# Copies of the driven inputs into the states' banks: one group at a time in place of two

**Profiler page.** How to read it: one execution, slowest core, us unless ns; L and a number is a source line. 1 busy time by engine, 2 the same in 40 slices (tenths; PEclk the granted TensorE clock), 3 DMA queues, 4 the chain that set the end, 5 groups by cost and what they waited for, 6 DMA issues and landing times. The chain is left out here.

```text
span 1698.2 us, 21684 instructions
## 1 busy us (share of the span) xinstructions
PE 1363.4 (80%) x7361; PEld 781.5 (46%) x7405; DVE 1030.5 (61%) x1499; ACT 817.5 (48%) x1130; POOL 588.5 (35%) x463
## 2 busy tenths in 40 slices
PE   4267587987887888774898988989719999999997
PEld 2022132243223324454434344333218888888886
DVE  2378995988698898227462733622655545555446
ACT  3557557745773653212485764867512222222221
POOL 3277776668575655020000000000023323233233
PEclk8676577999898799896999998999859999999998
DMA  4143432433243332000000000000033222321121
GB/s 167 51 141 105 157 131 80 133 122 113 81 147 113 116 123 76 0 20 1 2 1 2 2 3 3 2 2 1 5 103 111 63 89 91 90 84 61 60 63 56
DMA packets 67341, 117.55 MB, mean 69 GB/s; under 512 B 7585, under 2 KB 17057, under 8 KB 67233
## 3 DMA queue, kind: packets, MB, share of 16 engines
q1 hardware_dynamic: 67232, 116.19, 20.8%
HBM read 109.61 MB, written 6.55 MB: 68 GB/s over the span
## 5 line engine op out<-in xcount | busy, mean ns | idle before, releaser
L1061 ACT ACTIVATE probs<-banks 128x1024 f32<-128x1024 f32 (+3 forms) x320 | 268.8, 894 | 130.1 <-PE banks L1407 78.3
L225 POOL TENSOR_TENSOR h<-h,c_rep 128x1024 f32<-128x1024 f32 x128 | 302.3, 2361 | 65.2 <-DVE h L541 57.5
L541 DVE TENSOR_TENSOR_SCAN h<-decay,h_last,banks 128x512 f32<-128x512 f32 x256 | 324.6, 1268 | 0.0
L305 ACT ACTIVATE decay<-decay,a_rep 128x512 f32<-128x512 f32 x256 | 177.6, 717 | 123.6 <-DMA decay<-step_sizes 123.0
L531 DVE TENSOR_TENSOR banks<-banks,b_rep 128x512 f32<-128x512 f32 x256 | 173.7, 679 | 97.1 <-PE banks L701 96.9
L1615 POOL TENSOR_TENSOR h_lo<-e_hid,h_hi 128x512 fp32r<-128x512 f32 x96 | 124.1, 1292 | 283.8 <-ACT h_hi L1639 283.8
L1631 ACT ACTIVATE silu<-banks 128x512 f32<-128x512 f32 x96 | 57.5, 599 | 311.7 <-PE banks L1748 311.7
L1667 DVE TENSOR_TENSOR gu<-silu,banks 128x512 f32<-128x512 f32 x96 | 66.0, 687 | 188.5 <-PE banks L1748 187.4
L1404 PE MATMUL banks<-qT,kT 128*128 128x512 bf16 (+3 forms) x596 | 156.2, 355 | 18.2 <-ACT probs L1061 13.2
L701 PE MATMUL banks<-du_hi,pick 32*128 32x512 f32 x256 | 75.0, 588 | 109.8 <-DVE h L541 87.9
L1748 PE MATMUL banks<-xT_hi,gu_hi 128*128 128x512 f32 x384 | 152.5, 397 | 6.1 <-DVE x_tok L1718 6.1
(11 more groups left out here) (236 smaller groups left out, 2376.1 us busy)
## 6 DMA issues: line engine op xcount, KB each, us to landing
decay<-step_sizes SPq DMA_DIRECT2D x256, 256.0 KB
c_ring<-routing_weights SPq DMA_DIRECT2D x64, 192.0 KB, 2.8
c_ring<-routing_weights SPq DMA_DIRECT2D x64, 128.0 KB, 2.9
gu_raw<-in_gu_wT_dram SPq DMA_DIRECT2D x8, 768.0 KB, 4.6
step_sizes<-v SPq DMA_DIRECT2D x4, 1024.0 KB, 4.9
c_ring<-routing_weights SPq DMA_DIRECT2D x64, 64.0 KB, 2.4
down_raw<-in_down_wT_dram SPq DMA_DIRECT2D x8, 384.0 KB, 5.3
x_tok<-in_x_dram SPq DMA_DIRECT2D x4, 512.0 KB, 7.7
```

Of the source, the lines that this page charges most:

```text
L225: pool.tensor_tensor(h[:, Q % HELD, j:j + 2, :], h[:, Q % HELD, j:j + 2, :], c_rep[:, c % 2:c % 2 + 1, :].broadcast_to([P, 2, CHUNK]), ALU ...
L305: act.activation(decay[:, K % DECAYS, :], decay[:, K % DECAYS, :], ACT.Exp, scale=a_rep[:, column(K)]).then_inc(s_exp, 1)
L541: dve.tensor_tensor_scan(h[:, Q % HELD, j, :], decay[:, K % DECAYS, :], banks[:, U + K % 4, :], h_last[:, column(K)], ALU.mult, ALU.add).t ...
L1061: act.activation(probs[:, u % RING, 2 * hp:2 * hp + 2, off:], banks[:, 2 * (w % 2):2 * (w % 2) + 2, off:], ACT.Exp).then_inc(s_exp, 1)
```

**Starting point.**

| what | us |
|---|---|
| median of three runs | 1699.93 (1695.59 to 1704.85) |
| the profiled execution's own time | 1700.04 |
| its span in the trace | 1698.2 |
| first to last fill (start) | 80.3 to 671.1 |
| VectorE's waits for a fill, ahead of the multiply by B | 96.9 in 38 waits |
| TensorE's waits for a scan, ahead of a fill | 225.0 in 129 waits (weight loads and products counted apart) |
| TensorE busy, whole span | 1363.4 (80%) |
| VectorE busy, whole span | 1030.5 (61%) |

**Reference program.**

```python
def step(h, inp):
    dt_t, B_t, C_t, u_t = inp
    dA = jnp.exp(dt_t[..., None] * A)
    h = dA * h + (dt_t * u_t)[..., None] * B_t[:, None, :]
    y_t = jnp.sum(h * C_t[:, None, :], axis=-1) + D_param * u_t
    return (h, y_t)
_, ys = jax.lax.scan(step, h0, (dt, B_p, C_p, xc))   # along the tokens
```

**Patch.**

`fill` takes one group instead of two: its high part, then its low part, both on the same 32 rows of the array. It signals after each group. It is called in every turn, three groups ahead, in place of every second turn, two and three groups ahead. It waits for the scan that read the bank last, so every turn now has such a wait. The waits of those who count the fills are adapted.

```diff
--- before.py
+++ after.py
@@ -234,7 +234,7 @@
                 def rest_of_du(S):
                     pool.wait_ge(s_uhi, S + 1)
                     if S >= 2:
-                        pool.wait_ge(s_uf, PER_SLICE // 2 * (S - 1))
+                        pool.wait_ge(s_uf, PER_SLICE * (S - 1))
                     pool.tensor_tensor(du_lo[:, S % 2, :], v[:, S % EK, :], du_hi[:, S % 2, :].bitcast(F32), ALU.subtract).then_inc(s_ulo, 1)
 
                 def add_tap(k, e, tap):
@@ -394,7 +394,7 @@
                 def round_du(S):
                     act.wait_ge(s_du, S + 1)
                     if S >= 2:
-                        act.wait_ge(s_uf, PER_SLICE // 2 * (S - 1))
+                        act.wait_ge(s_uf, PER_SLICE * (S - 1))
                     act.activation(du_hi[:, S % 2, :], v[:, S % EK, :], ACT.Copy).then_inc(s_uhi, 1)
 
                 def z_gate(c, e):
@@ -525,7 +525,7 @@
 
                 def drive(K):
                     c = K // GROUPS_A
-                    dve.wait_ge(s_uf, K // 2 + 1)
+                    dve.wait_ge(s_uf, K + 1)
                     if K % GROUPS_A == 0:
                         dve.wait_ge(s_B, c + 1)
                     dve.tensor_tensor(banks[:, U + K % 4, :], banks[:, U + K % 4, :], b_rep[:, c % 2, :], ALU.mult).then_inc(s_drive, 1)
@@ -687,19 +687,16 @@
 
             @block.tensor
             def _(pe):
-                def fill(q):
-
-                    K = 2 * q
+                def fill(K):
+
                     s, i, j = K // PER_SLICE % 2, K % PER_SLICE // 4, K % 4
                     if K % PER_SLICE == 0:
                         pe.wait_ge(s_ulo, K // PER_SLICE + 1)
-                    if q >= 2:
-                        pe.wait_ge(s_scan, K - 2)
-                    for part in range(2):
-                        for a in range(2):
-                            rows = slice(32 * (j + a), 32 * (j + a) + 32)
-                            m = pe.matmul(banks[:, U + (K + a) % 4, :], pick[rows, i, :], (du_hi, du_lo)[part][rows, s, :], start=part == 0, stop=part == 1)
-                    m.then_inc(s_uf, 1)
+                    if K >= 4:
+                        pe.wait_ge(s_scan, K - 3)
+                    rows = slice(32 * j, 32 * j + 32)
+                    pe.matmul(banks[:, U + K % 4, :], pick[rows, i, :], du_hi[rows, s, :], start=True, stop=False)
+                    pe.matmul(banks[:, U + K % 4, :], pick[rows, i, :], du_lo[rows, s, :], start=False, stop=True).then_inc(s_uf, 1)
 
                 def sum_states(Q):
                     S, i = Q // 4, Q % 4
@@ -779,7 +776,8 @@
                 pe.wait_ge(s_C, 1)
                 spread(2, PRE)
                 pe.wait_ge(s_arep, 2)
-                fill(0)
+                for K in range(3):
+                    fill(K)
                 pe.wait_ge(s_load, 16 * len(late_loads))
 
                 def turn(c):
@@ -787,8 +785,8 @@
                     k = c - 1
                     for u in range(64):
                         K = c * 64 + u
-                        if u % 2 == 0 and K + 2 < ALL:
-                            fill(K // 2 + 1)
+                        if K + 3 < ALL:
+                            fill(K + 3)
                         if u % 4 == 0 and K // 4 >= 2:
                             sum_states(K // 4 - 2)
                         if pre:
```

**Predicted.** The prediction took the state-space stage as bound by VectorE, except in stretches where TensorE comes late. A cost of 24 us minus a gain of 12 made it about 12 us slower: 1712 us, range 1685 to 1745.

**Outcome.** The kernel now needs 2.2% more time.

The changed kernel takes 1736.95 us (median of four runs, 1734.72 to 1740.50) against 1699.55 us for the kernel before: ratio 1.0222, 95% interval 1.0195 to 1.0249. It is slower by 37 us. The profiled execution's span went from 1698.2 to 1732.9 us, and the last fill from 671.1 to 705.0 us, so nearly all of it was lost in the state-space stage.

What follows compares the result with a forecast made beforehand.

Steps and rivals of the forecast that it cites:

- Direction and mechanism: State-space stage: slower by over 0.5% (chance 0.50); a pair's high halves shared one step, lone copies need 0.66 us twice.
- the size of the cost: TensorE in the state-space stage: 0.66 us more a pair, about 84 us in all, partly hidden, 24 us on the path.
- full stretch of 40 us: State-space stretch with TensorE late and busy 37.22 or 35.91 us; about ten pairs add 6.6 us, overflowing by 2.5 to 4.
- The gain: State-space stage: even groups' copies one turn earlier let VectorE work off one group more; at most about 27 us, counted 12.
- later work in odd turns: TensorE also waits for a scan in odd turns and starts other work later; lowers the gain from about 27 to 12.

**Why the prediction was right in direction and too small.**

The main cause of the 37 us is that copies on 32 rows of the array no longer run side by side, and this acts in two ways together. Each copy takes TensorE twice as long, 0.66 us a group against 0.33, and TensorE runs longer at 1.2 in place of 2.4 GHz: 108 us of the second and third of the four chunks against 69. By an estimate, the 128 groups of these two chunks ask for 42 us more of TensorE (128 x 0.33), and the lower clock loses some 20 us of its work (half of 39); of these 62 us, 24 showed in the time of the two chunks. Taking away either one took away most of the loss. With the same rhythm and as much TensorE time a group (0.69 us), but products over all 128 rows, the clock stayed at 0.97 to 0.98 in these chunks and the kernel took 1693.18 us in place of 1736.95. With only the high half copied, on 32 rows (0.42 us a group), the clock was nearly as low as in the changed kernel (96 us at 1.2 GHz), and the kernel took 1705.09 us.

- **Direction and mechanism.** The prediction said slower, 1712 us, because two groups on different rows of the array had shared one step and lone copies cannot. That held, and so did its 0.66 us for a lone group (0.65 at full clock, 303.02 to 303.67 us). The Trainium skill (TensorE: Matmul & The Clock Gate, Part 3) says that small products on different row groups run concurrently in the array. The trace agrees: in the kernel before, two 32-row products took one step of 0.34 us, as long as a single 33-row product; put on the same rows, a pair of groups took 1.11 us in place of 0.66.
- **The step that failed: the size of the cost.** It put 24 us on the path, from 6.6 us of extra copies in each full stretch of 40 us that overflow by 2.5 to 4 us, with the clock of such stretches taken as it was before. Measured alone, in the old rhythm with both groups of a pair on the same rows, the loss of the side-by-side copies cost 52 us (1753.24 against 1701.0), though a pair there took 1.11 us and not 1.32. The term for a falling clock was missing: in the changed kernel four ordinary products took 3.78 us in place of 1.98 right after a run of lone copies, a group's copy took 1.15 us in place of 0.65, and one wait of VectorE for a copy reached 5.99 us.
- **The longer copies** cost little where the clock holds and much where it is low. Over 128 rows a third product, 0.23 us a group, raised the time from 1683.63 to 1693.18 us; on 32 rows the low half, 0.24 us a group, raised it from 1705.09 to 1736.95 us, with the time at 1.2 GHz in the two chunks going from 96 to 108 us.
- **The gain** was put at 12 us net of later work in odd turns, and a gain is there. The first chunk became 3.4 us shorter, and the changed kernel is 16 us faster than the one with the old rhythm and both groups on the same rows, although its copies are longer (1.32 against 1.11 us a pair). The added waits for a scan did not make it slow: TensorE's waits for a scan ahead of a copy fell from 225 to 149 us.
- **What stays open.** The products over 128 rows held the clock better than the kernel before did as well (16 against 69 us at 1.2 GHz in the two chunks). So no run has the longer copies at just the clock of the kernel before, and how the 37 us divide between the two effects is known by the estimate alone. These products also do away with changes between 32 and 128 rows at a copy, which was not tried by itself; so it is not shown whether the few rows or the changes keep the clock low. They add up four groups' inputs and served for timing only.

**What to carry to other kernels.**

When small products are taken out of a side-by-side arrangement, count more than their own steps: look at the granted clock of the stretches they stand in, since a lower clock slows every other product there too. A TensorE that is busy by its records can still be at half speed, so read the clock column beside the busy column before and after. And a change of rhythm and a change of how the array is used are two changes: measured apart here, the first gained 16 us and the second lost 52.

**What the runs showed of the hardware that was not expected.**

In the changed kernel the clock fell twice without a pause, at 306 and 477 us. Around 306 us TensorE was busy for 1.97 and 2.00 of 2 us, and the clock went to 0.50 inside a run of lone products on 32 and 33 rows that reaches from 303.02 to 306.77 us. The Trainium skill (TensorE: Matmul & The Clock Gate, Part 1) ties the lower clock to an idle TensorE. The other seven falls in the second and third chunks came after waits and agree; these two differ, and for them the measurement decides.

A product of the same 512 columns took a step of 0.34 us alone on 32 rows (303.02 to 303.36) and 0.23 us on all 128 rows in a row of such products (305.18 to 305.41 in the run with three products). With products over more rows than the work needs, these copies were shorter in a row and the clock stood higher, 0.94 and 0.93 in the second and third chunks: the changed kernel took 1683.63 us with its two products over 128 rows, 53 us less than with 32. That run sums four groups' inputs; a copy that selects one group over 128 rows was not built.
